# Applying a normalisation's four tiles in pieces between VectorE's products of a feed-forward group

## What was changed

With `following` alone, the first tile is applied behind the third product (m = 2), the second and third behind the fourth, and the last behind the fifth. With `this`, two tiles are applied behind the third product and two behind the fourth. Where both are there, `following` is applied as before, behind the sixth. The waits ahead of the apply stay with its first tile. No instruction is added or removed on VectorE's arithmetic.

```diff
+SHARES = ((0,), (1, 2), (3,))
...
-            def ln_apply(n, g, xn, turned):
-                dve.wait_ge(rstd_ready, n + 1 + LEAD)
-                dve.wait_ge(xnT_ready, turned * DC + LEAD)
-                for k in range(GT):
+            def ln_apply(n, g, xn, turned, tiles=range(GT)):
+                if 0 in tiles:
+                    dve.wait_ge(rstd_ready, n + 1 + LEAD)
+                    dve.wait_ge(xnT_ready, turned * DC + LEAD)
+                for k in tiles:
                     nc.vector.tensor_scalar(xn[:, k, :], res_tile(g * GT + k, 1), mean_var[:, k, 0:1], rstd[:, k:k + 1],
                                             ALU.subtract, ALU.mult).then_inc(xn_ready, 1)
...
-                        elif m == 2:
-                            ln_apply(this, g - 1, xn_attn, this - 1)
+                        elif m in (2, 3):
+                            ln_apply(this, g - 1, xn_attn, this - 1, range(2 * m - 4, 2 * m - 2))
...
-                        elif step == 2:
-                            ln_apply(following, g + 1 if then is None else then, xn_first, following - 1 if this is not None else following)
+                        elif step == 2 and this is not None:
+                            ln_apply(following, g + 1 if then is None else then, xn_first, following - 1)
+                        elif step in (2, 3, 4) and this is None:
+                            ln_apply(following, g + 1 if then is None else then, xn_first, following, SHARES[step - 2])
```

## What the kernel has to compute

```
x = x + 0.5 * ffn(layernorm(x))        # before the attention
x = x + attention(layernorm(x))        # 16 heads, 4 key heads, causal, rope
x = x + 0.5 * ffn(layernorm(x))        # after the attention
ffn(x)       = (silu(x @ gate.T) * (x @ up.T)) @ down.T     # 768 hidden units, scaled integer weights
layernorm(x) = (x - mean) / sqrt(var + 1e-5)
```

## Where the time went without the edit

| what | value |
|---|---|
| time, median of 3 runs | 2414.09 us (2413.22 to 2414.69) |
| the profiled execution | 2416.14 us, span 2414.3 us |
| TensorE busy (PE) | 2328.3 us, 96% |
| VectorE busy (DVE) | 1478.5 us, 61% |
| ScalarE busy (ACT) | 1037.8 us, 43% |
| GpSimd busy (POOL) | 1686.7 us, 70% |
| granted TensorE clock, mean | 0.991 |

### Its profile

One profiled execution on the slowest core, in us unless ns is written; L12 is line 12 of the kernel. 1 busy time (PEld: TensorE's weight loads), 2 busy tenths in 40 slices (PEclk: granted clock), 3 DMA queues, 4 the chain that ended last, 5 costly groups with the idle time before them and its releaser, 6 DMA issues.

```text
span 2414.3 us, 38730 instructions
## 1 busy us (share of the span) xinstructions
PE 2328.3 (96%) x12988; PEld 1679.1 (70%) x13092; DVE 1478.5 (61%) x3418; ACT 1037.8 (43%) x2124; POOL 1686.7 (70%) x1619
## 2 busy tenths in 40 slices
PE   7889999999999999999997999999999999999998
PEld 6667766776677667676786676667766776676667
DVE  5666656665566657664665766476656665576554
ACT  4344444444444444444444443444444444444434
POOL 5446886688776876687444568956985778677864
PEclk9989999999999999999999999999999999999999
DMA  4000000000000000000100000000000000000001
GB/s 135 1 1 1 1 1 1 1 1 1 1 1 1 1 1 1 1 1 1 50 20 1 1 1 1 1 1 1 1 1 1 1 1 1 1 1 1 1 1 36
DMA packets 11564, 16.80 MB, mean 7 GB/s; under 512 B 496, under 2 KB 10224, under 8 KB 11376
## 3 DMA queue, kind: packets, MB, share of 16 engines
q1 hardware_dynamic: 8448, 8.39, 1.1%
q0 software_dynamic: 1088, 3.67, 0.6%
q10 hardware_dynamic: 1840, 2.36, 0.3%
HBM read 10.22 MB, written 4.19 MB: 6 GB/s over the span
## 4 chain that ended last, share of the span: by engine, by line
PE 83%; issue 7%; POOL 5%; DVE 3%; ACT 1%; DMA 0%; POOLq 0%; DVEq 0%; ACTq 0%
PE bank L1024 20%; PE bank L1039 20%; PE bank L1012 12%; PE bank L1022 12%; PE bank L987 7%; PE bank L1059 5%; POOL split L492 3%; PE bank L998 3%; PE bank L1051 2%; PE bank L923 1%; PE bank L943 1%; POOL work L535 1%; DVE xn_first L705 1%; POOL rstd L486 1%; DMA work<-in_L_ffn_w_down 0%
## 5 line engine op out<-in xcount | busy, mean ns | idle before, releaser
L535 POOL TENSOR_TENSOR work<-work 128x512 f32<-128x512 f32 x960 | 1250.4, 1304 | 427.2 <-PE bank L1051 329.9
L650 ACT ACTIVATE work<-bank 128x512 f32<-128x512 f32 x1088 | 647.8, 599 | 660.7 <-PE bank L1024 497.2
L1024 PE MATMUL bank<-split 128*128 128x512 f32 x2176 | 679.9, 393 | 0.0
L799 DVE TENSOR_REDUCE chunk_max<-bank 128x1 f32<-128x512 f32 (+1 forms) x768 | 475.3, 642 | 263.9 <-PE bank L1012 259.2
L1039 PE MATMUL bank<-work,values 128*64 128x256 f32 x4352 | 529.7, 385 | 2.9 <-issue 2.6
L1022 PE MATMUL bank<-diag,ones_r 128*128 128x512 f32 x1088 | 476.7, 438 | 10.7 <-ACT values L610 5.2
L1024 PEld LDWEIGHTS bank<-split 128*128 128x128 f32 x2176 | 409.8, 188 | 80.6
L1039 PEld LDWEIGHTS bank<-work,values 128*64 128x64 f32 x4352 | 288.2, 136 | 204.0 <-issue 53.2
L1012 PE MATMUL bank<-split 128*128 128x512 f32 (+2 forms) x1280 | 419.3, 398 | 2.0 <-DVE chunk_max L802 2.0
L802 DVE CUSTOM_DVE_ANT_0 bank<-bank,causal 128x384 f32<-128x384 f32 (+3 forms) x512 | 284.2, 563 | 117.8 <-PE bank L1012 113.3
L1012 PEld LDWEIGHTS bank<-split 128*128 128x128 f32 x1280 | 236.4, 191 | 74.6 <-issue 29.8
(11 more groups left out here) (76 smaller groups left out, 2116.7 us busy)
## 6 DMA issues: line engine op xcount, KB each, us to landing
res<-in_L_attn_hidden_states SPq DMA_DIRECT2D x8, 512.0 KB, 3.8
out<-res SPq DMA_DIRECT2D x8, 512.0 KB, 2.9
wqkv<-in_L_attn_Wq POOLq DMA_DIRECT2D x2, 512.0 KB, 8.8
wout<-in_L_attn_Wo POOLq DMA_DIRECT2D x4, 256.0 KB, 11.1
work<-in_L_ffn_w_gate ACTq DMA_DIRECT2D x1, 768.0 KB, 4.8
work<-in_L_ffn_w_up ACTq DMA_DIRECT2D x1, 768.0 KB, 7.8
work<-in_L_ffn_w_down ACTq DMA_DIRECT2D x1, 768.0 KB, 11.9
cos_t<-rope_cos POOLq DMA_DIRECT2D x1, 512.0 KB, 13.9
```

Source lines behind the costliest of these rows:

```text
L535: nc.gpsimd.tensor_tensor(row_acc[:, u % 2, :], probsT[:, i % P_SLOTS, :], other, ALU.add).then_inc(added, 1)
L650: nc.scalar.activation(probsT[:, i % P_SLOTS, :], ring_bank[plan.bank(s)][:, :], ACT.Exp).then_inc(exp_done, 1)
L799: nc.vector.tensor_reduce(cell, src, AX_X, ALU.max).then_inc(ring_emptied["dve"], 1)
L1024: last = nc.tensor.matmul(sb_, keys[:, part, j * P:(j + 1) * P], queries[:, :, u * P:(u + 1) * P], start=False, stop=(part == 1 and j < u))
```

## Forecast, written ahead of the run

TensorE, 96% busy, bounds the kernel, so only its waits can be won: 3 to 9 us in nine groups, perhaps 0.4 us in each of two, together likeliest about 6 us; forecast 2408.5 us, range 2403.5 to 2412.5 us.

## Measured

Run time stayed within half a per cent, down by 0.45%.

The changed kernel takes 2403.9 us (2403.11 to 2404.86), the kernel before, run beside it, 2414.69 us (2413.22 to 2417.37). The ratio is 0.9955, with an interval of 0.9944 to 0.9967: 10.8 us or 0.45% faster. The forecast was 2408.5 us, with 2403.5 to 2412.5 us.

The account below looks back on a forecast made before the run.

Parts of the forecast that it names:

- What bounds the group: TensorE is busy 96% of the span, so only its waits can be won; the change adds and removes no arithmetic.
- Not all of it is won: the transposes need all four tiles: The 1.30 us bank wait goes, but VectorE still owes 4.5 us, so transposes begin at about 2364.9 instead of 2365.38.
- The price turns on whether the third apply slips in before GpSimd's next low part: In groups with following alone, the third apply's timing against GpSimd's earlier low part decides the transposes' gain: 0.8 or 0.1 us.
- the two cases: Third apply before GpSimd's next low part: transposes gain some 0.8 us; otherwise hardly 0.1 us.
- the late matmul: A later matmul's 0.22 us wait for a high part should go either way, as product six comes earlier.
- A group with the norm for the attention alone: Two groups with this alone may give 0.4 us each, estimated from the same move of product four.
- The four groups with both norms: Work ahead of following's statistics is the same sum and they still wait near their end for its apply: no gain.
- The way to a slower kernel: Three of four applies wait out a low part: 0.86 us more in 15 groups, half hidden, about 2420 us; slower 0.06.

## Afterwards

### Why the prediction was right, and where its middle was off

**What bounds the group: right.** TensorE's waits in the feed-forward groups were to be won, in the nine groups that apply the norm of the next group's input alone; the four with both norms were to give nothing. Measured from the first matmul of a group to that of the next, the nine became 8.9 us shorter together, the two with the norm for the attention alone 1.3 us, the four with both 0.03 us longer. With the norm for the attention put back into one piece the kernel took 2405.27 us; with that one alone in pieces 2413.53 us, where the kernel before took 2414.9 us.

**The main cause.** Before, VectorE's four applies stood in one block of 3.2 us between the third and the fourth product, and TensorE's sixth up product had to wait until the fourth product had read the bank that it needs. The transposes follow that up product, so they were late with it; the applies themselves had ended 1.7 us before the transposes began (10.82 and 12.52 us into the group read). The change puts the first apply into a hole in which the fourth product waits for GpSimd anyway (in one group it came 8.95 us after the group's first matmul with one apply ahead of it, and 8.94 us with none), and lets the fourth product go ahead of the other three. Two things follow. First, the wait for the bank is gone, and the transposes begin as soon as the last apply is done. That apply ends later than before (12.05 us into the group instead of 10.82), but still early enough for the transposes to gain 0.36 to 0.67 us in each of the nine groups (they begin at 12.10 us instead of 12.52 us in one, at 11.94 us instead of 12.61 us in another). Second, the sixth product comes earlier (12.03 us into the group instead of 13.57), so the down product runs in one piece of 5.99 us; from the transposes to the next group this gives 0.42 to 0.44 us in each of the nine (6.68 us instead of 7.11 in one). With two pieces of two applies, the bank's wait shrank and did not go, from 1.41 to 0.76 us in one group: the transposes began at 11.94 us there too, but the 7.11 us stayed, and the kernel took 2406.93 us.

**"Not all of it is won: the transposes need all four tiles": right, and decisive.** The wait for the fourth product's bank, 1.30 us in the group read, went, and a wait of 0.96 us for the last apply took most of its place. The prediction had the last apply end 4.5 us after the first began; it was 4.46 us (2349.32 to 2353.78). With all four applies moved behind the fifth product, no up product waited for its bank either, but the transposes then waited 1.9 to 2.9 us for the applies, and the kernel took 2425.99 us, longer than before. So the bank set the time before the change, and with its wait gone the last apply sets it. Not all of that loss is the order of the applies: in five of the nine groups the granted clock fell after the wait; the four groups at full clock were 0.74 to 0.95 us longer than before.

**"The price turns on whether the third apply slips in before GpSimd's next low part": it did, but the fourth was slow instead.** In five groups read in the changed kernel the second and third apply together took 0.73 to 1.20 us, and the last, in its own piece, 0.77 to 1.00 us where it takes 0.40 us alone. So the transposes gained neither the 0.8 us nor the 0.1 us of the two cases, but 0.42 and 0.67 us in the two groups above. The prediction followed the third apply only and left out that the fourth could meet a low part.

**The term that was mis-sized: the late matmul.** The prediction gave it the 0.22 us that the row shows as idle time. In the same group it was 6.32 us from the first matmul of the down product to the next group (2366.17 to 2372.49), and in the changed kernel, without the break, 5.83 us (2354.68 to 2360.51). So the break cost 0.49 us, more than twice what its row shows; 0.06 us were lost again ahead of it, from the transposes to the down product (0.85 us instead of 0.79), which leaves the 0.43 us. The wait at the bank shows too little in the same way: in a group whose row showed 0.40 us (1208.47 to 1209.94) the last gate and up products began 1.47 us apart, where 0.91 us is the pace, so it cost 0.56 us. The Trainium skill says in TensorE: Matmul & The Clock Gate, in the section "Step-by-step: what each phase is for", that the drain of one matmul is hidden behind the fill of the next when they follow each other, and that a single one can't hide it. The rows here agree in kind: 0.27 and 0.16 us were lost beyond the idle time. That the drain is the cause of these is not shown.

**The sum.** Forecast: 0.3 to 1.0 us in each of nine groups and 0.4 us in two, 6 us as the likeliest. Measured: 0.80 to 1.09 us in nine and 0.66 us in two, 10.2 us in the groups and 10.8 us by the medians. So the time lay at the fast end of the range, 0.4 us inside it. A group with the norm for the attention alone was worth 0.66 us where 0.4 us was forecast: in the first of the two the wait of 0.40 us for the bank cost 0.56 us by the distance of the products (96.04 to 97.51, where 0.91 us is the pace); what the other tenth of a microsecond was, the runs do not show.

**The four groups with both norms: right, and for the reason given.** Their wait of 0.38 us for the bank went too, but the later products there come when they came before, so the down product stands for them. In the timeline of the kernel after, in such a group:

```profile
56.19 0.50 PE L947 MATMUL bank<-downT,split 128*128 128x256 f32 x2 [0.17 <-ACT split L598]
...
57.41 1.69 PE L947 MATMUL bank<-downT,split 128*128 128x256 f32 x12 [0.71 <-ACT split L598]
...
60.45 1.09 PE L915 MATMUL bank<-ident_r,xn_first 128*128 128x128 f32 x8 [0.30 <-DVE xn_first L707]
```

Before, the first of these waits was not there and the second was 0.52 us: 0.36 us came back as waits, and the group's length did not change by more than 0.02 us.

**The way to a slower kernel did not come.** It needed three of four applies, and not two, to wait out a low part in all groups. The applies became hardly dearer anywhere: in the group read four in one piece took 3.22 us, and in pieces 1.27 + 0.73 + 1.00 = 3.00 us; over the nine groups it was 3.2 to 3.4 us in one piece and 3.0 to 3.6 us in pieces.

### What to carry to other kernels

Work that an engine has to do between two products costs least where the next product would wait for someone else anyway: look for the idle time ahead of each product, put one piece there, and no more than fits. Moving all of it out of the way of a product is not the same: it then stands in the way of whoever needs its last piece, and here that made the kernel 11 us slower, in part by a lower clock of TensorE, where pieces made it 11 us faster. When a wait goes, ask which wait stands behind it: here it was that for the last apply, and it decided what was left of the gain. Price a wait of TensorE by the distance of the matmuls on its two sides less their usual pace, not by the idle time alone.

### What the runs showed of the hardware

- An apply beside a running low part of GpSimd lasted about until that ended: begun at 2349.32 beside the first of two low parts that began at 2349.15 and took 2.59 us together, it took 1.27 us and ended at 2350.59, where half of the 2.59 us ends at about 2350.45. Two applies with little beside them took 0.73 us. The Trainium skill says in SBUF — State Buffer, in the section "SBUF: two separate sides", that a VectorE operation in a two-port mode and one of GpSimd contend for a shared pair of ports as for an exclusive lock, held for the whole instruction. These rows agree. What the traces add is that the loss can be free: without an apply there, VectorE stood idle for 1.75 us until GpSimd's low part was done.
- A wait of TensorE can cost more than its length. With all four applies behind the fifth product, waits of 1.92, 2.89, 1.92, 2.88 and 2.60 us for the applies were followed by a mean granted clock of 0.68 to 0.79 to the end of the group, between its levels of 1.2 and 2.4 GHz, and the eight transposes took up to 1.97 us where they take 1.09 us. It was not so after each such wait: in the four other groups, with waits of 2.69, 2.69, 1.92 and 2.67 us, it was 1.00 and the transposes took 1.09 to 1.10 us.
